# Turned probabilities times values, four heads to a quad: issued half by half across the heads, behind one wait

## The chip, the cores and the metric

One NeuronCore of a Trainium2 chip runs the whole kernel. The time is device microseconds of one execution, and the figure given for a kernel is the median of several runs. The engines are called PE (TensorE, matrix products and transposes), DVE (VectorE), ACT (ScalarE), POOL (GpSimd) and SP (SyncE, which issues the DMAs here).

## The reference, cut to what matters

The kernel computes a decoder layer: self-attention, a cross-attention on a short context, and a feed-forward part with routed low-rank additions, each followed by a layer norm. The change lies in the self-attention alone: 4 batches of 256 positions, 32 heads of width 16.

```python
q, k, v = jnp.split(hidden_states @ qkv_w + qkv_b, 3, axis=-1)   # (4, 256, 512) each
q, k = _rope(q, cos, sin), _rope(k, cos, sin)
scores = jnp.einsum('bqhd,bkhd->bhqk', q, k) * scale
scores = scores + (1.0 - causal) * MASK_VAL
probs = jax.nn.softmax(scores, axis=-1)
ctx = jnp.einsum('bhqk,bkhd->bqhd', probs, v).reshape(b, s, e)
return ctx @ out_w + out_b
```

The change touches the `einsum` of `probs` and `v`.

## The kernel before, in words

Each engine runs its own list of instructions, written out by hand, and engines wait for each other on semaphores that count upwards. The self-attention goes by quads: a quad is four heads of one batch, and there are 32 of them (8 for each of 4 batches). PE's list for a quad is the function `quad` (L1387), run from a loop over pairs of quads (L1402) with the first and the last quads written out around it. It is a pipeline over three quads. In the turn of quad i, PE

- turns the packed queries and keys of quad i + 1 (`turn_qk`, L1321, eight transposes),
- turns the first two heads' probabilities of quad i - 1 (`turn_probs_pair`, L1345, eight transposes to a pair of heads),
- turns the finished output of quad i - 2 (`turn_out`, L1372, two transposes),
- computes the second half of the scores of quad i (`scores`, L1330: four products on L1338 and two that add the causal mask on L1341),
- turns the last two heads' probabilities of quad i - 1,
- computes the first half of the scores of quad i + 1,
- multiplies the turned probabilities of quad i - 1 by its values (`values`, L1360, the function that is changed).

All transposes are recorded on L1248, the helper `turn`. ACT copies each head's turned probabilities from PSUM to the buffer `pts` in SBUF (`pt_out`, L523; the copies are recorded on the helper's line L492). After the second of the four copies it also copies the turned keys of the next quad (L515) and takes the exponential of the next quad's first half (L521). Then come the third and the fourth copy, the exponential of the second half, the copy of the unnormalised output (`ot_out`, L535) and the copy of the next turned queries (L511). DVE takes row maxima (L879), subtracts them (L883), and divides the output by its sum (L890, L894). POOL packs queries and keys (L346 to L350) and copies values into `vst` (L354).

In `values`, head j has two products, one for each half `kc` of the 256 keys. Both go to partitions 32j to 32j + 31 of bank 7, the second adding to the first, with 32 columns of `vst` (16 values, then 16 ones, which give the sum) as the loaded operand and 256 columns of `pts` streaming. Both are float32, so each product shows as two passes in the trace: a block has 16 matmul instructions. The semaphores around it are `pt_sb`, one count for each copy into `pts`; `pts_free`, one count for each head whose products have read `pts`, waited for by the next quad's copy of the same head (L528), by `ot_out` (all four, L536) and by POOL's copy of the next values (all four, L365); `v_ready`, and `o_norm`.

The heads' order and the waits as they stand before (L1365 to L1370):

```python
for j in range(4):
    pe.wait_ge(pt_sb, 4 * i + j + 1)
    for kc in range(2):
        last = mm(ps[32 * j:32 * j + 2 * D, 7, 0:SEQ], vst[:, par, kc, j, :],
                  pts[:, j, kc * SEQ:(kc + 1) * SEQ], start=kc == 0, stop=kc == 1)
    last.then_inc(pts_free, 1)
```

Later, the cross-attention has a block of the same shape: `norms_scores` (L1439) takes the squared norms of four batches with four float32 products of 256 columns on the same four groups of 32 partitions (L1445), one product each, behind one wait.

Of the kernel before, what the change touches and what calls it, by code (L numbers as in the profile page):

```python
# [44 lines left out]
def decoder_layer(nc, xT, x, ctxT, mask, wqkv, qkvb, wout, outb, wqT, wkT, wvT, woT, qn, kn,  # L45
                  gateT, baseT, baseb, loraAT, loraB, rope, ident, causal, order, out):
    with ExitStack() as ctx:
# [6 lines left out]
        def sem(name):  # L54
# [107 lines left out]
        v_ready, pt_mm, pt_sb, pts_free, ot_sb, ob_mm, o_rec, o_norm = map(  # L162
            sem, ("v_ready", "pt_mm", "pt_sb", "pts_free", "ot_sb", "ob_mm", "o_rec", "o_norm"))
# [1073 lines left out]
        def _(pe):  # L1237
            mm = nc.tensor.matmul

            def product(dst, left, right):  # L1240

                n = [(k, a, b) for k in range(KC) for a, b in PASSES]
                for at_, (k, a, b) in enumerate(n):
                    last = mm(dst, left(a, k), right(b, k), start=at_ == 0, stop=at_ == len(n) - 1)  # L1244
                return last

            def turn(dst, src):
                return nc.tensor.transpose(dst, src, identf[:])  # L1248
# [8 lines left out]
            for i, (a, b) in enumerate(((0, 0), (1, 0), (0, 1))):  # L1257
# [4 lines left out]
                for k in range(KC):  # L1262
                    last = mm(ps[:, 0, :], ctxs[:, a, k, 0:P], kvs[:, 0, b, k, :],
                              start=i == 0 and k == 0, stop=i == 2 and k == KC - 1)
# [6 lines left out]
            for v in range(4):  # L1271
# [3 lines left out]
                for g in range(2):  # L1275
                    own = slice((2 * (v % 2) + g) * XD, (2 * (v % 2) + g + 1) * XD)
                    last = product(ps[:, 6 + v % 2, g * B * XS:(g + 1) * B * XS],
                                   lambda a, k: kvs[:, v // 2, a, k, own], lambda b, k: ctxs[:, b, k, :])
                last.then_inc(v_mm, 1)
            pe.wait_ge(d_const, 16 * NCONST)  # L1280
            for u in range(4):
# [3 lines left out]
                for g in range(4):  # L1285
                    last = turn(ps[:, 4 + u % 2, g * P:(g + 1) * P], knat[:, u, g * XD:(g + 1) * XD])
# [73 lines left out]
            def values(i, par, first=False):  # L1360

                pe.wait_ge(v_ready, i + 2)
                if not first:
                    pe.wait_ge(o_norm, i)
                for j in range(4):  # L1365
                    pe.wait_ge(pt_sb, 4 * i + j + 1)
                    for kc in range(2):
                        last = mm(ps[32 * j:32 * j + 2 * D, 7, 0:SEQ], vst[:, par, kc, j, :],  # L1368
                                  pts[:, j, kc * SEQ:(kc + 1) * SEQ], start=kc == 0, stop=kc == 1)
                    last.then_inc(pts_free, 1)  # L1370

            def turn_out(i):  # L1372

# [13 lines left out]
            def quad(i, par, out=True, more=True):  # L1387


                if more:  # L1390
                    turn_qk(i + 1)
                turn_probs_pair(i - 1, 1 - par, 0, not more)
                if out:
                    turn_out(i - 2)
                scores(i, par, 1)
                turn_probs_pair(i - 1, 1 - par, 1)
                if more:
                    scores(i + 1, 1 - par, 0)
                values(i - 1, 1 - par, not out)
# [10 lines left out]
            for half in range(2):  # L1410
                turn_probs_pair(NI - 1, 1, half, True)
            values(NI - 1, 1)

            def queries(g, j, nh):
# [197 lines left out]
            for n in range(2):  # L1612
                for t in range(4):
                    last = turn(ps[:, 2 + n, t * P:(t + 1) * P], lowm[:, 4 * n + t])
# [61 lines left out]
```

## Time and profile before

| | |
|---|---|
| median of 3 runs | 866.38 us (865.96 to 867.39) |
| span of the profiled execution | 866.2 us |
| median of the runs over that span | 0.2 us |
| PE busy | 805.0 us, 93% of the span |
| DVE, ACT, POOL busy | 590.9, 406.9, 402.7 us |
| mean granted TensorE clock | 0.969 of full speed |

The profile gives the span as the profiled execution's own time. A page of the profile has the busy time of each engine, the groups of instructions by line, and the chain of waits, followed back from the last instruction. The timeline lists instructions in order of time; neighbours of one line and shape are merged into one piece with a count, and a narrow window shows the instructions in flight in it, merged in the same way. Starts are in microseconds from the span's start. PE's matmuls are pipelined and overlap, so that the duration of one (some 0.4 us) is far above the distance to the next.

### The profile page before, as it was taken

The numbers are of one execution on the slowest core, as the hardware profiler recorded it, in microseconds if no ns is written. First come the engines' busy times: TensorE is split into PE (matmuls) and PEld (weight loads), VectorE is DVE, ScalarE is ACT, GpSimd is POOL, SyncE is SP. The second block draws the span as 40 slices with busy tenths as digits, with TensorE's granted clock in tenths as the row PEclk, the third lists the DMA queues.
The fourth block names the chain that finished last, engine by engine and source line by source line (L and its number), as shares of the span: only waits on it lengthen the run. The fifth ranks groups of instructions, "written<-read, shape, count | busy, mean of one in ns | idle before, by whom it ended". The sixth has DMA issues, their size and how long they took to land.

```text
span 866.2 us, 15008 instructions
## 1 busy us (share of the span) xinstructions
PE 805.0 (93%) x4904; PEld 626.9 (72%) x4904; DVE 590.9 (68%) x896; ACT 406.9 (47%) x746; POOL 402.7 (46%) x493
## 2 busy tenths in 40 slices
PE   5899989999999989997999999999999999968995
PEld 4788857777777667675877778787787777746873
DVE  4977788888888958354575756757666675666535
ACT  2100068888888854333535454353643626434111
POOL 3521343333334244476565564745547464453502
PEclk9899979999999999998999999999999999978898
DMA  8402000000000303111011110111102002000002
GB/s 319 164 13 81 4 1 1 0 0 0 0 0 0 121 14 106 42 42 56 15 51 44 36 48 24 48 36 36 48 24 61 0 0 97 0 0 1 2 1 97
DMA packets 18438, 35.40 MB, mean 41 GB/s; under 512 B 3056, under 2 KB 3824, under 8 KB 17776
## 3 DMA queue, kind: packets, MB, share of 16 engines
q1 hardware_dynamic: 18416, 35.12, 12.3%
q8 instruction: 12, 0.20, 0.1%
q14 instruction: 10, 0.08, 0.0%
HBM read 33.02 MB, written 2.10 MB: 41 GB/s over the span
## 4 chain that ended last, share of the span: by engine, by line
PE 64%; DVE 16%; issue 10%; POOL 7%; ACT 2%; DMA 1%; DVEq 0%; POOLq 0%; SPq 0%; ACTq 0%
PE ps L1244 23%; PE ps L1248 13%; PE ps L1486 7%; PE ps L1368 5%; PE ps L1449 5%; DVE wxs L747 3%; PE ps L1475 3%; PE ps L1338 3%; PE ps L1341 2%; DVE vwa L1014 2%; DVE vwb L1014 2%; PE ps L1445 1%; DVE prob L988 1%; PE ps L1584 1%; POOL xres L382 1%
## 5 line engine op out<-in xcount | busy, mean ns | idle before, releaser
L1244 PE MATMUL ps<-x1T,wqs 128*128 128x512 f32 x768 | 190.1, 397 | 1.4 <-DVE x1T L938 1.4
L1244 PEld LDWEIGHTS ps<-x1T,wqs 128*128 128x128 f32 x768 | 143.8, 190 | 31.5 <-DVE x1T L938 1.6
L612 ACT ACTIVATE sq<-ps 128x512 f32<-128x512 f32 x64 | 38.2, 596 | 123.3 <-PE ps L1244 122.9
L879 DVE TENSOR_REDUCE small<-ps 128x4 f32<-128x1024 f32 x64 | 78.0, 1218 | 6.0 <-PE ps L1341 2.9
L883 DVE TENSOR_TENSOR sb<-ps,small 128x1024 f32<-128x1024 f32 x64 | 78.3, 1224 | 2.2
L521 ACT ACTIVATE sb<-sb 128x1024 f32<-128x1024 f32 x64 | 68.0, 1063 | 16.6 <-DVE sb L883 16.6
L492 ACT ACTIVATE pts<-ps 128x512 f32<-128x512 f32 x128 | 70.1, 604 | 10.8 <-PE ps L1248 10.7
L492 ACT ACTIVATE qkt<-ps 128x512 fp32r<-128x512 f32 x64 | 38.4, 601 | 73.6 <-PE ps L1248 73.6
L399 POOL TENSOR_TENSOR prob<-prob,maskx 128x512 f32<-128x512 f32 x32 | 41.9, 1311 | 60.0 <-DVE prob L988 60.0
L1248 PE MATMUL ps<-identf,sb 128*128 128x128 f32 x512 | 68.7, 277 | 1.1 <-ACT sb L521 0.7
L1449 PEld LDWEIGHTS ps<-KTx,qT 128*128 128x128 f32 x512 | 59.6, 191 | 13.2 <-issue 13.2
L1244 PE MATMUL ps<-ws,xs 128*128 128x512 f32 x288 | 67.3, 396 | 1.2 <-ACT KTx L507 1.2
L1244 PEld LDWEIGHTS ps<-ws,xs 128*128 128x128 f32 x288 | 55.2, 192 | 13.2 <-issue 1.6
L1449 PE MATMUL ps<-KTx,qT 128*128 (+1 forms) x512 | 64.0, 278 | 0.0
L1248 PEld LDWEIGHTS ps<-identf,sb 128*128 128x128 f32 x512 | 58.2, 142 | 4.0 <-ACT sb L521 1.2
L393 POOL TENSOR_TENSOR small<-small,mhalf 128x8 f32<-128x8 f32 x32 | 52.5, 1642 | 17.5 <-DVE small L982 17.2
L1020 DVE TENSOR_TENSOR yacc<-ps,yacc 128x512 f32<-128x512 f32 x64 | 43.0, 684 | 23.6 <-PE ps L1486 23.3
L1014 DVE TENSOR_TENSOR vwb<-ps,vwb 64x512 fp32r<-64x512 f32 x64 | 44.1, 689 | 19.7 <-ACT vwb L492 18.8
L409 POOL TENSOR_TENSOR prob<-prob,small 128x512 f32<-128x512 f32 x32 | 33.4, 1044 | 51.4 <-DVE small L1001 51.4
L1475 PE MATMUL ps<-wxs,vsp 128*128 128x512 f32 x192 | 54.9, 423 | 1.5 <-DVE vwa L1014 1.5
L1486 PE MATMUL ps<-vwb,pT 128*128 128x512 f32 x192 | 48.5, 399 | 8.0 <-DVE yacc L1020 7.8
L1014 DVE TENSOR_TENSOR vwa<-ps,vwa 64x512 fp32r<-64x512 f32 x64 | 44.0, 688 | 15.3 <-ACT vwa L492 14.4
(162 smaller groups left out, 1541.0 us busy)
## 6 DMA issues: line engine op xcount, KB each, us to landing
wqraw<-in_wqT SPq DMA_DIRECT2D x32, 256.0 KB, 2.6
wxraw<-in_woT SPq DMA_DIRECT2D x32, 256.0 KB, 2.6
wraw<-in_wqkv SPq DMA_DIRECT2D x3, 1024.0 KB, 12.3
kvraw<-in_wkT SPq DMA_DIRECT2D x2, 1024.0 KB, 6.7
kvraw<-in_wvT SPq DMA_DIRECT2D x2, 1024.0 KB, 10.8
xraw<-in_xT SPq DMA_DIRECT2D x8, 256.0 KB, 2.8
xres<-in_x SPq DMA_DIRECT2D x8, 256.0 KB, 2.6
out_y<-fout SPq DMA_DIRECT2D x8, 256.0 KB, 2.0
```

What stands on the lines that cost most here:

```text
L393: nc.gpsimd.tensor_tensor(small[:, 80:88], small[:, 72:80], mhalf[:], ALU.pow).then_inc(n_r, 1)
L492: return nc.scalar.activation(dst, src, ACT.Copy)
L521: nc.scalar.activation(sb[:, par, c], sb[:, par, c], ACT.Exp, scale=0.25).then_inc(s_exp, 1)
L879: nc.vector.tensor_reduce(top_of(c), scores_of(c), AX.X, ALU.max).then_inc(s_max, 1)
L883: tt(sb[:, par, c].rearrange("p (j r) k -> p r j k", r=2), scores_of(c), over(top_of(c), SEQ), ALU.subtract).then_inc(s_free, 1)
L1014: last = tt(vws(2 * pair + d)[own, 1, head // 2, :], ps[XS * d:XS * (d + 1), 5 + n % 2, :], vws(2 * pair + d)[own, 0, head // 2, :].bitcas ...
L1244: last = mm(dst, left(a, k), right(b, k), start=at_ == 0, stop=at_ == len(n) - 1)
L1248: return nc.tensor.transpose(dst, src, identf[:])
L1368: last = mm(ps[32 * j:32 * j + 2 * D, 7, 0:SEQ], vst[:, par, kc, j, :], pts[:, j, kc * SEQ:(kc + 1) * SEQ], start=kc == 0, stop=kc == 1)
L1449: last = mm(ps[:, 2, t * XS:(t + 1) * XS], qT[:, j % 2, t * P:(t + 1) * P], KTx[:, g, t // 2 * XS:(t // 2 + 1) * XS], start=True, stop=True)
L1475: last = mm(ps[:, 5 + n % 2, :], vsp[:, a, n // 4 * P:(n // 4 + 1) * P], wxs[:, n % 4, w, :], start=i == 0, stop=i == 2)
L1486: last = mm(ps[:, y_bank(c), :], pT[:, a, p, 2 * b + c, :], vws(b)[:, w, p, :], start=i == 0, stop=i == 5)
```

## The change

`values` takes the half `kc` as its outer loop and the head `j` as its inner loop. The four waits, each for one head's copy, become one wait for the fourth copy, ahead of all the products. Each head's second product still counts `pts_free` up by one, so that the four counts now come at the block's end. The products, their operands and the number of instructions are the same.

```diff
-                for j in range(4):
-                    pe.wait_ge(pt_sb, 4 * i + j + 1)
-                    for kc in range(2):
+                pe.wait_ge(pt_sb, 4 * i + 4)
+                for kc in range(2):
+                    for j in range(4):
                         last = mm(ps[32 * j:32 * j + 2 * D, 7, 0:SEQ], vst[:, par, kc, j, :],
                                   pts[:, j, kc * SEQ:(kc + 1) * SEQ], start=kc == 0, stop=kc == 1)
-                    last.then_inc(pts_free, 1)
+                        if kc == 1:
+                            last.then_inc(pts_free, 1)
```

## Rows read from the trace of the kernel before

**Rows 1.** Page, part 1; groups by form; line 1368's own view (ns minimum/median/maximum).

```profile
PE 805.0 (93%) x4904; PEld 626.9 (72%) x4904; DVE 590.9 (68%) x896; ACT 406.9 (47%) x746; POOL 402.7 (46%) x493
...
L1368 PE MATMUL ps<-pts,vst 128*32 128x256 f32 x512 | 52.0, 385 | 0.0
...
L1368 PE MATMUL ps<-pts,vst x512: 379/379/403, 124.2 to 314.1; 128*32 128x256 f32 x171
```

**Rows 2.** Chain of waits in order of time, 195 to 225 us: start, us, what.

```profile
203.39 1.55 PE ps L1368 x16
```

**Rows 3.** Timeline, one quad from 200 us: start, us, engine, [idle before <- releaser].

```profile
200.34 1.08 ACT L492 ACTIVATE pts<-ps 128x512 f32<-128x512 f32 x2 [0.28 <-PE ps L1248]
...
201.31 0.61 ACT L492 ACTIVATE qkt<-ps 128x512 fp32r<-128x512 f32 x1
...
201.79 1.07 ACT L521 ACTIVATE sb<-sb 128x1024 f32<-128x1024 f32 x1
...
202.74 1.10 ACT L492 ACTIVATE pts<-ps 128x512 f32<-128x512 f32 x2
...
203.32 1.62 PE L1368 MATMUL ps<-pts,vst 128*32 128x256 f32 x16
...
204.31 1.06 ACT L521 ACTIVATE sb<-sb 128x1024 f32<-128x1024 f32 x1 [0.47 <-DVE sb L883]
...
204.87 1.09 PE L1248 MATMUL ps<-identf,pack 128*128 128x128 f32 x8
205.12 0.29 POOL L354 COPY vst<-vx 128x128 f32 x1 [2.80 <-PE ps L1368]
205.27 0.37 ACT L492 ACTIVATE ot<-ps 128x256 f32<-128x256 f32 x1
...
205.80 1.07 PE L1248 MATMUL ps<-identf,sb 128*128 128x128 f32 x8
...
209.41 1.62 PE L1368 MATMUL ps<-pts,vst 128*32 128x256 f32 x16
```

**Rows 4.** Timeline of PE, five narrow windows from 203.30 to 204.56 us, line 1368.

```profile
203.32 0.40 PE L1368 MATMUL ps<-pts,vst 128*32 128x256 f32 x1
...
203.32 0.48 PE L1368 MATMUL ps<-pts,vst 128*32 128x256 f32 x3
...
203.32 0.62 PE L1368 MATMUL ps<-pts,vst 128*32 128x256 f32 x4
...
203.56 0.73 PE L1368 MATMUL ps<-pts,vst 128*32 128x256 f32 x7
...
204.34 0.59 PE L1368 MATMUL ps<-pts,vst 128*32 128x256 f32 x2
```

**Rows 5.** Waits between 131 and 300 us: total us, times, longest us.

```profile
ACT pts L492 <- PE ps L1248: 7.7, 28, 0.3
```

**Rows 6.** Timeline of PE, four narrow windows from 491.17 us, line 1445 of cross-attention.

```profile
491.18 0.40 PE L1445 MATMUL ps<-sq,ones 128*32 128x256 f32 x1
...
491.18 0.42 PE L1445 MATMUL ps<-sq,ones 128*32 128x256 f32 x4
...
491.18 0.62 PE L1445 MATMUL ps<-sq,ones 128*32 128x256 f32 x5
...
491.18 0.64 PE L1445 MATMUL ps<-sq,ones 128*32 128x256 f32 x8
491.75 0.32 PE L1449 MATMUL ps<-KTx,qT 128*128 x1
```

**Rows 7.** Timeline of PE from 104 us, at the lower clock.

```profile
113.11 1.97 PE L1248 MATMUL ps<-identf,pack 128*128 128x128 f32 x8 [2.00 <-POOL pack L350]
```

**Rows 8.** Windows: stretch, busy of PE, PEld, DVE, ACT, POOL, granted clock, DMA, GB/s.

```profile
334.00:358.00 24.00, 21.20 (x104) 16.47 (x103) 16.86 (x33) 9.62 (x18) 11.07 (x12) 1.00 0.29 83
...
388.80:395.60 6.80, 2.66 (x12) 1.86 (x10) 1.60 (x5) 1.09 (x3) 5.78 (x5) 1.00 0.26 77
395.60:402.50 6.90, 6.00 (x16) 4.53 (x16) 3.75 (x6) 2.09 (x4) 5.83 (x5) 0.51 0.12 43
```

## The prediction

> **What bounds the kernel now.** I read the page first: TensorE (PE) is counted busy for 93% of the span, and the products of turned probabilities and values, line 1368, are 512 instructions with 52.0 us of it, 32 quads of 16 (two passes for each of the eight float32 products) [rows 1]. The chain of waits says the same: through the attention stage it runs on PE alone, and line 1368 has 1.55 us of each quad [rows 2]. Read so, the block is 1.55 us of PE work, and a better order would shorten it. Both views count a matmul as busy from start to end and take the union, so a wait behind one running head does not appear.
>
> The timeline of one quad, all engines, shows what is under it [rows 3]. ScalarE works without a gap from 200.34 to 203.84: two copies of turned probabilities, the copy of the keys, an exponential, and the last two copies. PE's block starts at 203.32, while the last two copies still run, and lasts to 204.94. The next block starts 6.09 us later. Narrow windows of the same timeline take the block apart [rows 4]. A first pass lasts 403 ns, a later one 379 [rows 1], so a start is the end of the piece less one of these. Head one starts at 203.32 and head three at 203.32 + 0.48 - 0.40 = 203.40, with head two between them; the next start, the fourth, is a second pass: 203.32 + 0.62 - 0.38 = 203.56. The heads thus stream side by side already, each at one pass in about 0.22 us (0.24 after the first). The fourth head starts only at 203.56 + 0.73 - 0.40 = 203.89, 0.05 us after the fourth copy ended, and its last pass starts at 204.34 + 0.59 - 0.38 = 204.55. So the end of the block is set by the fourth copy and by one chain of four passes: 0.24 + 0.22 + 0.22 = 0.67 us from first start to last.
>
> **The loop behind it.** From the fourth copy (203.84): 0.05 to the start of head four, 0.67 for its chain, 0.31 until the next transposes load at 204.87, 0.93 for them, then from 205.80 the first four transposes of the next probabilities, and ScalarE's next first copy, which waited for PE in all 28 quads between 131 and 300 us (7.7 us, up to 0.3 each) [rows 5]. Its four copies with what stands between take 3.50 us without a wait. That closes at 6.09 us, and every piece of it is end to end: what lengthens the block's end by a nanosecond lengthens each quad by one.
>
> **The change, part by part.** *The waits on copies one to three are removed.* Heads one to three no longer run while copies three and four do. This takes away cover, not path: PE now stands idle from 203.39, where the chain passes from the scores to the block [rows 2], to 203.89, 0.50 us a quad. Nothing starts later by that, since head four, alone, already needs until the same end.
>
> *The order is turned.* Sixteen passes, four on each head's 32 columns, start together behind the fourth copy. The trace has this very order for two passes: the norms of cross-attention, line 1445, are also four float32 products of 256 columns on the four groups of 32 [rows 6]. First passes: the first ends 0.40 after its start, all four within 0.42, so the fourth head starts 0.02 after the first. The fifth start, a second pass, is at 0.62 - 0.38 = 0.24, and the last at 0.64 - 0.38 = 0.26. So four streams side by side run at the full pitch, and head four lies 0.02 us behind head one. The block's last start moves from 0.67 to 0.69 us behind the fourth copy's arrival: **+0.02 us a quad**. Bounds: 0 if the stagger vanished, and -0.075 if the wake-up (0.05) and the longer first pass (0.24 less (0.67 - 0.24) / 2 = 0.215, about 0.025) were both hidden; upwards, below. I take 0.02, since line 1445 has the same shape, columns and wake-up.
>
> *The gap to the next transposes* stays at 0.31: behind line 1445 it is 491.75 - (491.18 + 0.26) = 0.31 [rows 6], behind today's block 204.87 - 204.55 = 0.32 [rows 3, 4].
>
> *The releases of the probability buffers (pts_free) come later and together.* Today heads one to three release theirs some 0.5 us ahead of head four. ScalarE's next first copy needs the first at about 206.4, 1.5 us after the block's end, so this costs nothing; without that cover it would cost at most the 0.5 us. The copy of the outputs and GpSimd's copy of values wait for all four. The first starts at 205.27, queued behind the exponential of 204.31 to 205.37, so it has 0.3 us of cover. The second waits 2.80 us today and is needed only at the next block, 4 us later [rows 3]. DMA, SyncE's queue and VectorE see nothing: no DMA is issued or passed, and nothing on VectorE waits for pts_free.
>
> *Behind the one wait* are queued, on PE, the 16 passes and then the next transposes; the instructions of the waits taken out ran while PE stood at the fourth wait, so they give nothing back.
>
> **Sum.** 32 blocks, each on the path as far as the rows show: 32 x 0.02 = +0.6 us. On the profiled span of 866.2 that gives 866.8, on the median of the runs, 866.38 (0.2 above the span), **867.0 us**. The three runs lie between 865.96 and 867.39, so some 0.2% (1.7 us) is what can be told from no change: this is inside it.
>
> **Rivals.** *The four releases meet, and the array is held (slower).* Four semaphore increments now fall within 0.02 us, where today three come within 0.08 and the last stands alone. If each must be through before the array is drained, three are added to the tail. A whole trip of an increment, ScalarE's end to PE's start, took 0.05 us, so three cost up to 0.15; times 32 that is 4.8, and the time 866.4 + 0.6 + 4.8 = 871.8. Against it: the next weight load begins at 204.87, before the last product's end at 204.94 [rows 3], so the drain does not wait for the increment even now. It decides once the last increment is later than that load may start. 0.10, of which 0.01 with so little exposed that it stays within 0.2%.
>
> The Trainium skill (TensorE: Matmul & The Clock Gate, "The cost: per-tile semaphore tail") speaks against the change here: increments of tiles that end together serialize at about 26 ns each, and it wants one on the last tile alone. By that figure three more would be an estimated 0.079 us a quad, 2.5 us in all, and 869.5; no row of this trace has four increments in one tail.
>
> *The passes do not interleave in the new order (slower).* If products went strictly in the order written, each product's second pass would hold the next head, eight products would take 8 x 0.24 = 1.9 us where the chain takes 0.67, and 32 x 1.2 gives about 905. Against it: in line 1445 the four first passes start within 0.02 us and the second ones follow at 0.24 [rows 6]. 0.01.
>
> The same page (Part 3, "What overlaps and what doesn't") says that matmuls start and end strictly in program order; this trace disagrees, since head three's first start (203.40) lies ahead of head one's second pass (203.56) [rows 4].
>
> *Four streams do not last four passes (slower).* Rows show them for two passes and, today, for one, as head four joins the other three. If two heads at a time went, +0.67 a quad, 888. 0.01.
>
> *The clock falls (slower).* PE gains a gap of 0.50 us a quad, busy some 92% of 6.11. At the lower clock eight transposes took 1.97 us instead of 1.09 [rows 3, 7], so the 2.5 us of PE between fourth and first copy would double: one stretch of 7 us costs about 2.5, and 869.5. The stretch at 1.2 GHz at 395.6 followed one with PE busy 2.66 of 6.80 us; at 21.20 of 24.00 (88%) the full 2.4 GHz was granted throughout [rows 8]. 0.03.
>
> *The block shortens after all (faster).* If both the wake-up and the long first pass are hidden, 32 x -0.075 = -2.4, 864.0. Nothing shows it; line 1445 has both. 0.05.
>
> **How the numbers follow.** The forecast has 0.80. Same: 0.80 + 0.01 = 0.81; slower 0.09 + 0.01 + 0.01 + 0.03 = 0.14; faster 0.05. The range goes from no stagger less the runs' spread below their median (866.38 - 0.42, say 865.9) to one increment exposed, 867.0 + 32 x 0.05 = 868.6, which takes in the spread above; the rest is left out.
>
> **What would show it.** Right: PE has a new idle time of about 0.5 us before the block, put down to the copy on ScalarE; the block is one piece of about 1.07 us (0.69 + 0.38) instead of 1.62; line 1368's busy time (1369 after) falls from 52.0 to about 34 and PE's by some 16 us, while the quad stays at 6.11 us. That is the lesson if it holds: busy time goes and the span does not. Wrong: a block over 1.1 us (passes do not interleave), a gap to the next transposes over 0.31 (increments), a granted clock below full between 131 and 300 us, or a quad under 6.09.

## The result, and the profile after

The changed kernel took 868.46 us (median of 12 runs, 865.53 to 870.14), the kernel before 865.97 (12 runs, 864.15 to 867.89). The ratio is 1.0027, with a 95% interval of 1.0016 to 1.0038: slower by some 2.4 us. A second measurement of the same two kernels, below, gave 1.0040 (1.0023 to 1.0058). The time lies inside the range given, at its top; the forecast of "within 0.2%" did not come true.

What the change does to a quad is nevertheless what was forecast. First the page of the changed kernel, part 1, beside [rows 1]:

```profile
PE 789.6 (91%) x4904; PEld 614.2 (71%) x4904; DVE 589.7 (68%) x896; ACT 407.5 (47%) x746; POOL 402.7 (46%) x493
```

Then its groups by form, the block's line (it is still 1368):

```profile
L1368 PE MATMUL ps<-pts,vst 128*32 128x256 f32 x512 | 34.3, 385 | 16.5 <-ACT pts L492 16.5
```

The block's busy time fell from 52.0 to 34.3 us, and 16.5 us of waiting for the copies on ACT appeared ahead of it. PE is busy for 15.4 us less, in a kernel that is longer. The wait was there before; it stood under the first three heads' matmuls. The timeline of one quad, beside [rows 3]:

```profile
202.03 1.10 ACT L492 ACTIVATE pts<-ps 128x512 f32<-128x512 f32 x2
...
203.18 1.07 PE L1368 MATMUL ps<-pts,vst 128*32 128x256 f32 x16 [0.50 <-ACT pts L492]
...
204.19 1.09 PE L1248 MATMUL ps<-identf,pack 128*128 128x128 f32 x8
204.55 0.29 POOL L354 COPY vst<-vx 128x128 f32 x1 [2.92 <-PE ps L1368]
...
209.30 1.07 PE L1368 MATMUL ps<-pts,vst 128*32 128x256 f32 x16 [0.50 <-ACT pts L492]
```

The fourth copy ends at 203.13, the block starts 0.05 later, lasts 1.07 us, and PE stood still for 0.50 us before it. The four first passes, in a narrow window of PE's timeline, beside [rows 4, 6]:

```profile
203.18 0.40 PE L1368 MATMUL ps<-pts,vst 128*32 128x256 f32 x1 [0.50 <-ACT pts L492]
...
203.18 0.42 PE L1368 MATMUL ps<-pts,vst 128*32 128x256 f32 x4 [0.50 <-ACT pts L492]
```

They start within 0.02 us, as on line 1445. The last pass starts at 203.18 + 1.07 - 0.38 = 203.87, and the next transposes at 204.19, 0.32 later, as before. The chain of waits of the changed kernel, from 195 us, now shows the loop that had to be put together by hand before:

```profile
200.61 0.61 ACT qkt L492
201.22 0.35 ACT sb L521
201.62 0.35 issue
202.03 1.11 ACT pts L492 x2
203.18 1.07 PE ps L1368 x16
204.25 1.48 PE ps L1248 x12
```

The copies on ACT, with the keys' copy and an exponential among them, then the block, twelve transposes, and round again. With no matmul over the wait, the same view follows the copies. Over 15 quads, from the block of rows 3 on:

| | block in rows 3 | block 15 quads later | us a quad |
|---|---|---|---|
| before | 203.32 | 294.72 | 6.093 |
| after | 203.18 | 294.88 | 6.113 |

So +0.02 us a quad, 0.56 us in the 28 quads of the loop. The other 1.8 us are not there. The timelines of PE behind the loop, first before, then after:

```profile
294.72 1.62 PE L1368 MATMUL ps<-pts,vst 128*32 128x256 f32 x16
...
300.81 1.62 PE L1368 MATMUL ps<-pts,vst 128*32 128x256 f32 x16
...
306.04 1.93 PE L1368 MATMUL ps<-pts,vst 128*32 128x256 f32 x16
...
309.45 1.04 PE L1248 MATMUL ps<-identf,attc 128*128 128x128 f32 x8
...
312.69 1.81 PE L1368 MATMUL ps<-pts,vst 128*32 128x256 f32 x16
```

```profile
294.88 1.07 PE L1368 MATMUL ps<-pts,vst 128*32 128x256 f32 x16 [0.50 <-ACT pts L492]
...
301.09 1.07 PE L1368 MATMUL ps<-pts,vst 128*32 128x256 f32 x16 [0.59 <-ACT pts L492]
...
306.61 1.07 PE L1368 MATMUL ps<-pts,vst 128*32 128x256 f32 x16 [0.90 <-ACT pts L492]
...
309.05 1.73 PE L1248 MATMUL ps<-identf,attc 128*128 128x128 f32 x8
310.57 3.26 PE L1248 MATMUL ps<-identf,sb 128*128 128x128 f32 x16
314.61 1.07 PE L1368 MATMUL ps<-pts,vst 128*32 128x256 f32 x16 [0.78 <-ACT pts L492]
```

Take the ends of the four blocks. Before they lie 6.09, 5.54 and 6.53 us apart (296.34, 302.43, 307.97, 314.50), after 6.21, 5.52 and 8.00 (295.95, 302.16, 307.68, 315.68). The first block outside the loop comes 0.11 later (6.094 and 6.205 before the ends are rounded): its idle time is 0.59 instead of 0.50, so PE took 0.14 us from the end of the copy instead of 0.05. The last comes 1.47 later, and eight transposes at 309.05 took 1.73 us instead of 1.04. The windows of the changed kernel say why:

```profile
131.00:300.00 169.00, 155.53 (x1494) 113.45 (x1493) 147.08 (x168) 148.44 (x251) 60.02 (x190) 1.00 0.03 11
304.00:308.90 4.90, 2.91 (x32) 1.94 (x32) 2.97 (x5) 3.97 (x8) 3.12 (x1) 1.00 0.00 0
308.90:312.40 3.50, 3.50 (x19) 3.27 (x20) 1.17 (x4) 0.94 (x2) 2.20 (x2) 0.55 0.00 0
```

PE was at 1.2 GHz for nearly all of the stretch from 309 to 312 us (granted clock 0.55). In the stretch ahead of that it was busy for 2.91 of 4.90 us; in the kernel before the same stretch has 3.97, and the full 2.4 GHz afterwards:

```profile
304.00:308.90 4.90, 3.97 (x35) 2.52 (x33) 3.37 (x5) 3.98 (x7) 3.31 (x1) 1.00 0.00 0
308.90:312.40 3.50, 2.98 (x25) 2.67 (x26) 1.17 (x4) 1.92 (x5) 1.80 (x2) 1.00 0.00 0
```

The profile after has two further short falls of the clock in cross-attention, where the code is the same. The first of them:

```profile
442.30:445.70 3.40, 3.40 (x9) 2.67 (x9) 2.57 (x6) 0.00 (x0) 1.61 (x3) 0.51 0.29 77
```

The kernel before did 16 matmuls in this stretch instead of 9, at the full clock, and had a long fall of its own later, where PE has less to do:

```profile
767.70:784.80 17.10, 12.30 (x33) 9.01 (x34) 11.43 (x19) 9.80 (x17) 4.67 (x4) 0.50 0.00 0
442.30:445.70 3.40, 3.40 (x16) 2.50 (x15) 2.42 (x6) 0.00 (x0) 1.61 (x3) 1.00 0.26 77
```

What such a fall costs, and what becomes of it, shows in the starts of the same matmuls in both timelines: the norms block at about 402 us, 18 products behind a gap of PE, the scores at the end of cross-attention, and line 1584, which is 1585 after. First before, then after:

```profile
402.58 0.64 PE L1445 MATMUL ps<-sq,ones 128*32 128x256 f32 x8
...
442.00 4.53 PE L1486 MATMUL ps<-vwb,pT 128*128 128x512 f32 x18 [1.03 <-DVE yacc L1020]
...
756.67 2.00 PE L1449 MATMUL ps<-KTx,qT 128*128 x16
...
814.06 2.99 PE L1584 MATMUL ps<-bases,x2T 128*128 128x512 f32 x12
```

```profile
402.64 0.64 PE L1446 MATMUL ps<-sq,ones 128*32 128x256 f32 x8
...
442.06 5.95 PE L1487 MATMUL ps<-vwb,pT 128*128 128x512 f32 x18 [1.03 <-DVE yacc L1020]
...
759.56 2.00 PE L1450 MATMUL ps<-KTx,qT 128*128 x16
...
814.32 2.99 PE L1585 MATMUL ps<-bases,x2T 128*128 128x512 f32 x12
```

The fall at 442 us makes the 18 products 1.42 us longer, and the two falls together move the scores from 0.06 to 2.89 us late. But line 1584 is only 0.26 us late: from the scores to there the granted clock was 0.88 after and 0.79 before. Behind the attention stage time came back as well: from the end of the last block to the norms block it is 88.08 us before (314.50 to 402.58) and 86.96 after (315.68 to 402.64), with a granted clock from 390 us to the norms block of 0.73 and 0.86. So in this pair of profiles much of the time lost at the lower clock in one place was made up in another.

One more thing about the two profiles. The run that was profiled after has a span of 866.4 us and a time of 868.26, so 1.9 us lie around a span. The profile before, with its span of 866.2, must then be of a run of about 868, at the top of what was timed; a second profile of that kernel has a span of 864.2 at 865.94. The two spans of 866.2 and 866.4 hide the difference.

### The profile page after: what moved, and what is told of

Same layout as the page of the kernel before. It is cut to its first block, busy times and chain, and to the rows that moved or that the text cites. A ratio compares the mean times of both kernels' runs of the same rounds, so it can differ in the third digit from the quotient of the medians.

```text
span 866.4 us, 14980 instructions
## 1 busy us (share of the span) xinstructions
PE 789.6 (91%) x4904; PEld 614.2 (71%) x4904; DVE 589.7 (68%) x896; ACT 407.5 (47%) x746; POOL 402.7 (46%) x493
## 4 chain that ended last, share of the span: by engine, by line
PE 53%; DVE 15%; issue 14%; ACT 10%; POOL 6%; DMA 1%; ACTq 1%; POOLq 0%; DVEq 0%; SPq 0%
PE ps L1244 23%; PE ps L1248 8%; PE ps L1487 7%; PE ps L1450 5%; ACT pts L492 5%; PE ps L1368 4%; DVE wxs L747 3%; PE ps L1476 3%; DVE vwa L1014 2%; ACT qkt L492 2%; DVE vwb L1014 2%; PE ps L1446 1%; ACT sb L521 1%; DVE prob L988 1%; PE ps L1585 1%
## 5 line engine op out<-in xcount | busy, mean ns | idle before, releaser
L1487 PE MATMUL ps<-vwb,pT 128*128 128x512 f32 x192 | 52.9, 428 | 8.0 <-DVE yacc L1020 7.8
```

The costliest lines, as they stand in the source:

```text
L1487: last = mm(ps[:, y_bank(c), :], pT[:, a, p, 2 * b + c, :], vws(b)[:, w, p, :], start=i == 0, stop=i == 5)
```

## The experiments

Theories: **A**, the change costs only the 0.02 us a quad, and the rest is spread of the runs. **B**, the lost cover costs more, since PE's gaps let the clock fall at the end of the stage. **C**, added later: the stage's later end moves the falls of the clock in what follows. Ratios are to the kernel before, measured on the same chip in turn; the kernels were timed on three chips, so the medians of different groups of rows are not to be set side by side.

| kernel | median us | ratio | 95% interval | us a quad in the loop | clock at about 309 us | falls from 405 to 760 us |
|---|---|---|---|---|---|---|
| again_before | 865.85 | 0.9999 | 0.9985 to 1.0013 | 6.09 | full | 0 |
| again_after | 868.24 | 1.0040 | 1.0023 to 1.0058 | 6.11 | full | 2 |
| wait_only | 867.71 | 1.0034 | 1.0017 to 1.0051 | 6.14 | falls | 0 |
| order_only | 865.36 | 0.9998 | 0.9985 to 1.0010 | 6.09 | full | 0 |
| wait_filled | 867.67 | 1.0015 | 0.9998 to 1.0032 | 6.11 | full | 0 |
| delay_only | 867.00 | 1.0015 | 1.0000 to 1.0029 | 6.09 | full | 0 |
| new_in_loop | 866.21 | 1.0000 | 0.9984 to 1.0016 | 6.11 | full | 1 |
| new_outside_loop | 866.36 | 1.0011 | 0.9998 to 1.0025 | 6.09 | full | 0 |
| one_release | 868.89 | 1.0030 | 1.0018 to 1.0043 | 6.11 | falls | 3 |
| keys_ahead_old | 865.22 | 0.9987 | 0.9975 to 0.9998 | 6.07 | full | 0 |
| keys_ahead_new | 867.15 | 1.0013 | 1.0000 to 1.0026 | 6.09 | full | 0 |
| later | 869.24 | 1.0040 | 1.0027 to 1.0052 | 6.11 | full | 3 |

The last two columns are of the one profiled run of each kernel. The changed kernel's first profile falls at about 309 us and twice from 405 to 760 us.

### Both kernels again

No edit.

> The kernel before, unchanged, for a second profile and the clock of each run. Theory A (the change costs only the head's stagger of 0.02 us in each quad, and the rest of the measured 2.5 us is spread of the runs): ratio 1.000, and the granted clock falls at other places than in the first profile, so that the two spans differ by 1 us or more. Theory B (the lost cover costs a further 1.5 us about the last quads, where PE's longer gaps let the clock fall): ratio 1.000 too, and the clock is full from 131 to 316 us, as in the first profile. Quads 6.09 us apart in both.

> The changed kernel again, for a second profile. Theory A: ratio 1.001 or less, quads 6.11 us apart, the clock full at the end of the attention stage this time. Theory B: ratio about 1.003 (+2.4 us) as measured, quads 6.11 us apart, and again a fall of the granted clock between 300 and 316 us, with the last block's end 1 us or more later against the loop's last quad than in the kernel before.

The kernel before came out the same (0.9999), the changed one slower again (1.0040; its median is 2.4 us higher, two of its runs took over 872 us), so spread is not the answer and A falls. But this second profile of the changed kernel has the full clock after the stage's gaps (windows):

```profile
304.50:309.40 4.90, 2.91 (x32) 1.95 (x32) 2.96 (x5) 3.98 (x8) 3.11 (x1) 1.00 0.00 0
309.40:312.90 3.50, 3.20 (x26) 2.65 (x26) 1.17 (x4) 1.92 (x5) 2.21 (x2) 1.00 0.00 0
```

PE's work ahead of it is the same 2.91 of 4.90 us. So the gaps make a fall possible and do not make it certain; B's expectation of a fall here did not come true in this run.

### The wait or the order

The first kernel is wait_only, against the kernel before:

```diff
+                pe.wait_ge(pt_sb, 4 * i + 4)
                 for j in range(4):
-                    pe.wait_ge(pt_sb, 4 * i + j + 1)
                     for kc in range(2):
```

> One wait for all four copies, but the products head by head as before. The four chains start behind one another at the distance of four passes' issue, 0.013 us as heads one and two had it before, so the last head starts some 0.04 us behind the first. Both theories: quads 6.13 us apart (6.09 + 0.04), +1.2 us over 32 quads. Theory A: ratio 1.001 to 1.0015. Theory B: the lost cover is the same as in the changed kernel, so the same fall at the end comes on top: 1.003 to 1.004. If matmuls could not pass each other, the block would last 16 passes and the quad be 2.6 us longer.

And order_only, against the changed kernel:

```diff
-                pe.wait_ge(pt_sb, 4 * i + 4)
                 for kc in range(2):
                     for j in range(4):
+                        if kc == 0:
+                            pe.wait_ge(pt_sb, 4 * i + j + 1)
```

> The new order, half by half across the heads, but with each head's wait ahead of its first half as before. Heads one to three run their first halves while the third and fourth copies go on; their second halves stand behind the fourth head's first half. Head four's chain sets the end. Both theories: quads 6.09 to 6.10 us apart. Theory A: ratio 1.000. Theory B: part of the cover is back (about 0.46 of 0.50 us is busy again), so the clock stays full at the end of the stage and the ratio is 1.000. A ratio of 1.002 or more would say that the order, not the wait, costs the time.

It is the wait. With the waits by head, the new order costs nothing (0.9998, quads of 6.09 us); with the one wait, the old order costs as much as the change (1.0034), and its quads are 6.14 us, 0.04 over those of before. A block of each, in the timelines, first the one wait in the old order, then the new order with its four waits:

```profile
203.43 1.09 PE L1368 MATMUL ps<-pts,vst 128*32 128x256 f32 x16 [0.50 <-ACT pts L492]
```

```profile
202.56 1.62 PE L1369 MATMUL ps<-pts,vst 128*32 128x256 f32 x16
...
203.13 0.57 PEld L1369 LDWEIGHTS ps<-pts,vst 128*32 128x32 f32 x10 [0.35 <-ACT pts L492]
```

Head by head behind one wait the block is 1.09 us long instead of 1.07: four chains of four passes go side by side even when each head's passes are issued one after another. So the order written has next to nothing to give; PE lets the heads pass each other in both.

### Filling the gap, and a plain delay

First wait_filled, against the changed kernel:

```diff
+                for c in range(3):
+                    turn(ps[:, 1, c * P:(c + 1) * P], identf[:])
                 pe.wait_ge(pt_sb, 4 * i + 4)
```

> The changed kernel with three useless transposes of the identity ahead of the one wait in each quad, so that PE works through 0.33 us of its 0.50 us gap; the block still starts when the fourth copy arrives. Theory B (the gap lets the granted clock fall at the end of the attention stage): quads 6.11 us apart, full clock between 300 and 316 us, ratio about 1.001 (+0.7 us). Theory C (the stage's later end alone moves the falls of the clock in what follows): ratio 1.003 as in the changed kernel. If the transposes delay the block, the quads show it by more than 6.12 us.

And delay_only, against the kernel before:

```diff
             quad(1, 1, out=False)
+            for c in range(6):
+                turn(ps[:, 1, c % 4 * P:(c % 4 + 1) * P], identf[:])
```

> The kernel before with six useless transposes ahead of the loop, 0.65 us of PE work on the path: all that follows comes 0.65 us later, with no gap added and the quads 6.09 us apart. Theory B: ratio 1.0008 (+0.65 us). Theory C: the shift alone brings what the change brought, ratio 1.002 to 1.004.

With useless work in the gap the block's timeline is that of the changed kernel, but for the idle time, and the ratio is 1.0015 (0.9998 to 1.0032), below the changed kernel's two; the intervals overlap.

```profile
203.43 0.49 PE L1248 MATMUL ps<-identf 128*128 128x128 f32 x3
...
204.10 1.07 PE L1370 MATMUL ps<-pts,vst 128*32 128x256 f32 x16 [0.17 <-ACT pts L492]
```

The full clock in its profile is what B expected; its interval excludes neither expected value (1.001, 1.003), so the time decides nothing. The delay put 0.40 us on the path and measured 1.0015 (1.0000 to 1.0029), +1.3 us at its middle, between the two expectations: undecided.

### Inside and outside the loop

```diff
-            def values(i, par, first=False):
+            def values(i, par, first=False, new=False):
...
-            def quad(i, par, out=True, more=True):
+            def quad(i, par, out=True, more=True, loop=False):
...
-                values(i - 1, 1 - par, not out)
+                values(i - 1, 1 - par, not out, loop == True)
...
-                    quad(2 * u + par, par)
+                    quad(2 * u + par, par, loop=True)
```

Here `new` picks the changed block, else the block of before. In the converse, `loop == False` stands, and the last block is the changed one.

> The new order and the one wait in the 28 quads of the loop alone; the four blocks outside it as before. Quads in the loop 6.11 us apart (+0.56 us). Theory B with the cause in the last quads' gaps: full clock between 300 and 316 us, ratio 1.0007. Theory B with the cause in the loop's gaps, or theory C: ratio 1.002 to 1.004.

> The converse: as before in the loop, the new order and the one wait in the first block and the last three. Quads 6.09 us apart, the block after the loop some 0.11 us later. Theory B with the cause in the last quads' gaps: a fall of the clock at about 309 us in part of the runs, ratio 1.001 to 1.002 (+1 to +1.6 us). Cause in the loop's gaps, or theory C: ratio 1.0002.

In the loop alone the change measured 1.0000 (0.9984 to 1.0016), outside alone 1.0011 (0.9998 to 1.0025). By their middles the two halves, 0.0 and 0.9 us, add up to less than the 2.4 of both, but each is uncertain by more than 1 us, so this does not show that the costs fail to add. The loop's interval does exclude the 1.002 to 1.004 that were expected if the loop's gaps alone, or a later end of the stage, were the cause; the other's excludes neither of its two expected values. The steady cost is there in each where it should be: quads of 6.11 us in the one; in the other 6.09, and the first block behind the loop with its 0.59 us of idle time:

```profile
298.90 1.07 PE L1369 MATMUL ps<-pts,vst 128*32 128x256 f32 x16 [0.59 <-ACT pts L492]
...
306.88 1.04 PE L1248 MATMUL ps<-identf,attc 128*128 128x128 f32 x8
```

Here too PE was busy for only about 3.0 us of the 4.9 ahead of the transposes at 306.88, and these took 1.04 us, at the full clock. The fall at about 309 us was seen in three of the five profiles that have the gaps in the loop and behind it (the changed kernel's first, wait_only, one_release), and in none of the nine others.

### The four releases

Against the changed kernel:

```diff
-                        if kc == 1:
-                            last.then_inc(pts_free, 1)
+                last.then_inc(pts_free, 4)
```

> The changed kernel, but the four counts of pts_free are made by the block's last product alone, as one increment of 4. If four increments that meet held PE (the slower rival of the prediction), the gap to the next transposes would fall below the changed kernel's 0.31 us and the quad below 6.11 us. If they cost PE nothing, quads stay at 6.11 us and the gap at 0.31; only GpSimd's copy of the values starts earlier against the block's end. Theory B: a fall of the clock at about 309 us in part of the runs as in the changed kernel, ratio 1.003.

The releases cost PE nothing. The gap to the next transposes is the changed kernel's (202.79 + 1.07 - 0.38 = 203.48 to 203.80: 0.32), quads are 6.11, and the ratio is 1.0030:

```profile
202.79 1.07 PE L1368 MATMUL ps<-pts,vst 128*32 128x256 f32 x16 [0.50 <-ACT pts L492]
...
203.80 1.09 PE L1248 MATMUL ps<-identf,pack 128*128 128x128 f32 x8
...
204.08 0.29 POOL L354 COPY vst<-vx 128x128 f32 x1 [2.85 <-PE ps L1368]
```

Only POOL sees them: its copy starts 0.22 us after the block's end (203.86), with four increments 0.30 (204.25 to 204.55), some 0.03 us for each of the three more. The Trainium skill's figure for increments that meet, 26 ns each (TensorE: Matmul & The Clock Gate, "The cost: per-tile semaphore tail"), is near that. But it is a delay of whoever waits for the last increment; PE's next weight load does not.

### Useful work in the gap

The kernel keys_ahead_old against the kernel before, first in PE's list, then in GpSimd's `pack_qk` for all quads but the first; keys_ahead_new has the same edits against the changed kernel.

```diff
                 if more:
-                    turn_qk(i + 1)
+                    turn_qk(i + 1, (0,))
...
                     scores(i + 1, 1 - par, 0)
+                if keys:
+                    turn_qk(i + 2, (1,))
                 values(i - 1, 1 - par, not out)
...
                 pool.wait_ge(tr_k, i + 1)
+                pool.wait_ge(tr_q, i)
```

Part 0 of `turn_qk` is the queries, part 1 the keys; `keys` is off in the last two quads, and the first three quads' keys are turned ahead of `quad(1, 1, out=False)`.

> The kernel before, with the four transposes of the next quad's keys moved ahead of the block of products, so that they run while PE stands at the fourth copy; GpSimd's packing then waits for the queries' transposes as well. On the path from the fourth copy to the next first copy, 0.44 us of PE (four transposes at 0.109) are gone. If the copies on ScalarE and this path are the only loop, the quad falls from 6.09 to 5.65 us (28 x 0.44 = 12 us less, 854). If the loop over VectorE's second half, its exponential and the transposes of the first two heads ends next, which the timeline of before puts at about 5.83 us (the exponential ends at 205.37 where the transposes then want it at 205.25), 28 x 0.26 = 7 us less: 859, ratio 0.992.

> The same move in the changed kernel: the keys' transposes fill its 0.50 us gap. The block starts at the later of the fourth copy and the transposes' drain (about equal, 203.86 to 203.89 in the timeline of before). Quads 0.02 us longer than with the old order if the copies' loop binds, equal if VectorE's does: 5.67 or 5.83 us, 854 to 860 us. With the gap gone no fall of the clock at about 309 us if the loop's gaps make it; the gaps of the last three blocks stay.

Both expectations promised far too much: quads of 6.07 us, not 5.65 or 5.83. The timeline of keys_ahead_old (its line 494 is the copies' helper) shows what binds next:

```profile
203.56 1.06 ACT L523 ACTIVATE sb<-sb 128x1024 f32<-128x1024 f32 x1 [0.49 <-DVE sb L885]
...
204.52 0.36 ACT L494 ACTIVATE ot<-ps 128x256 f32<-128x256 f32 x1
...
204.79 0.60 ACT L494 ACTIVATE qkt<-ps 128x512 fp32r<-128x512 f32 x1
...
205.44 0.42 PEld L1250 LDWEIGHTS ps<-identf,sb 128*128 128x128 f32 x4 [0.35 <-ACT qkt L494]
```

The second head's probabilities go to the bank that the turned queries leave, so they wait for ACT to copy those, behind the exponential and the output on its list. That loop, by way of DVE, was just 0.02 us short of the bound one. Still, 0.9987 (0.9975 to 0.9998) is the lowest ratio of all the kernels measured here. With the new order the same move gives 1.0013, and 0.02 us a quad more: its chain of waits goes through the block again in every second quad. That is 0.6 us of the 2.2 between the two ratios; the rest is not explained by it.

### A start moved on purpose

Against the changed kernel:

```diff
             quad(1, 1, out=False)
+            for c in range(24):
+                turn(ps[:, 1, c % 4 * P:(c % 4 + 1) * P], identf[:])
```

> The changed kernel with 24 useless transposes ahead of the loop, some 2.4 us of PE on the path (six of them cost 0.40 of their 0.65 us in the kernel before). Theory C, in the form that the other profiles suggest (the falls of the clock within cross-attention, which the changed kernel's profiles have and those of the kernel before do not, come from when the stage starts and not from what runs in it): the shift moves the start away from where they come, the falls between 405 and 760 us vanish, and the 2.4 us come back in part or whole: ratio to the kernel before 1.003 to 1.004, the same as the changed kernel. Rival (nothing depends on the start, time only adds): 1.006, 871 us, with falls in cross-attention as before.

The ratio is 1.0040, as theory C had it, and not 1.006, though 24 transposes take 2.84 us at 124.63. The path by which C got there is wrong: the falls in cross-attention are still there, three of them, as the windows of this kernel say.

```profile
442.80:446.20 3.40, 3.35 (x8) 2.70 (x9) 2.59 (x6) 0.00 (x0) 1.61 (x3) 0.51 0.25 81
...
657.90:661.30 3.40, 3.40 (x9) 2.65 (x8) 2.51 (x6) 0.00 (x0) 1.61 (x3) 0.50 0.31 78
```

What the run does show is that part of the 2.8 us of added work ahead of the loop came back, by the middles most of it: 1.0040 stands against 1.0027, 1.0040 and 1.0030 without it, each 0.0011 to 0.0018 either way, and 1.006 is outside its interval (1.0027 to 1.0052).

## Why the prediction was right or wrong

**The loop behind the block: right.** The path from the fourth copy round to the next first copy was the bound one, and each of its terms stayed: 0.05 to the start, 0.32 to the next transposes, ACT's copies without a wait. The new chain of waits shows it line by line.

**The order, +0.02 us a quad: right in size.** 6.113 against 6.093, the stagger of line 1445. But it is the price of four heads that start together behind one wait, and not of the order: the new order with the four waits has quads of 6.09, the old order with the one wait 6.14. That the order matters so little was argued from the starts within a block and is now shown by these two runs.

**The releases: right to be costed at nothing**, and the slower rival built on them fell (one_release).

**"Takes away cover, not path": the step that failed.** For the loop it holds. But cover is also what keeps PE at work, and that step looked only at what starts later. The clock stood among the rivals at 0.03, argued from a stretch of cross-attention with PE busy for 88% at the full clock [rows 8]; the last blocks of the attention stage have far less than that (2.91 of 4.90 us), and the prediction never looked at them apart from the loop. It priced a fall at 2.5 us; the one at 309 us cost 1.47 on the spot. That rival's mechanism came in three of the five profiles that have the gaps in the loop and behind it. How much of the measured time it makes is not shown, since the way from the stage's end to the norms block is 1.12 us shorter in the same profile.

**"32 blocks, each on the path": mis-sized.** The first block behind the loop cost 0.11 us, not 0.02, as the wake-up there is 0.14 us instead of 0.05; the last two are off the path unless the clock falls. What runs without a fall: 28 x 0.02 + 0.11 = 0.7 us, against the 0.6 predicted.

**The time of before: a loose footing.** The span of 866.2 was set beside the median of 866.38 as if 0.2 us lay between the two; it is 1.9. The difference of the two medians is not touched by that, but the profile was of a run at the top of its kernel's spread, and its falls of the clock were taken as the kernel's own.

**What stays open.** 0.7 us are steady, and 1.5 more come on the spot where the clock falls at about 309 us, in three of five profiles. Only the 0.7 us are accounted for in every profile. From the end of the stage's first block to the end of the span, the kernels with four waits need 740.7, 740.2 and 740.6 us (before, again_before, order_only), the changed kernel's two profiles 741.8 and 740.3, wait_only, with the fall at 309 us, 740.8, and one_release 743.9. These differ with where the clock falls, by more than the 2.4 us to be explained, so that single profiles do not show what the medians do.

In cross-attention, five of the six profiles with the loop's gaps and one wait have falls (not wait_only), none of the other eight. Two falls made the way from the norms block to the scores 2.8 us longer in both profiles of the changed kernel, three made it 4.3 longer in one_release and later; from the scores to line 1584 some 2.6 us came back in the first two and 2 us in the other two. The mean granted clock of a run hardly differs with and without the change (0.972 over the 12 runs of the changed kernel, 0.971 over those of again_after, 0.972 over those of again_before). So the lower clock comes about as often and in other places, which on balance seem to be worse ones.

Why the falls move there was not tested, but the traces narrow it down. Each fall in cross-attention begins within 0.5 us of the end of one and the same gap of PE, 1.03 us long, which comes back about every 53 us in all 14 profiles, with the change and without. And from the end of the fall at about 400 us to the start of the norms block it is 0.8 to 1.6 us in the five profiles that have such falls, and 0.1 to 0.4, 1.7 or 1.8 us in the nine that have none. So the change need not touch that code: by what it does earlier, it can shift where the work there lies in time, which is theory C in a form that no run tested. This was read from the finished traces; no run set that distance on purpose, and the added work of later left it at 1.6.

## What to carry to other kernels

A matmul in flight hides a wait: before a block is called work, take it apart in narrow windows, and see which of its parts starts last and what that part waited for. Waits by part cost nothing here, while one wait for all takes PE's cover away; where PE must stand, useful work belongs there, and even then the next loop may be close behind. Look at the thin ends of a stage on their own, since a gap that left the clock full in a dense loop here went with a fall of the clock where PE had little to do, in three of five profiles. And before a loss is put down to the place where it is seen, follow the start of the same matmul through both traces: it can come back further on.

## What was not expected of the hardware

A lower clock cost as much time in cross-attention as in the thin end of the attention stage (1.42 and 1.47 us for a fall of 3.4 us), and shorter falls elsewhere gave back 2.6 us, so that the difference between two kernels at 757 us (2.89) was not that at 814 us (0.26). And the mean clock of a run says little about its time: at a mean of 0.971, three runs of the changed kernel took 868.0 to 870.1 us and three of again_before 865.8 to 866.0.
